# Half of the w2 ring's loads move from the GpSimd queue to the sync queue

## The edit

Of the eight w2 pieces of a half, those with an even number stay on the GpSimd queue; those with an odd number are issued by the sync engine, with semaphores of their own (yp0 to yp7). Their waits are the same as before. They are emitted at the same place in the code, and so stand in the sync queue ahead of the f_xn load and the w1ring loads of the chunk.

```diff
                "gp0", "gp1", "gp2", "gp3", "gp4", "gp5", "gp6", "gp7",
+               "yp0", "yp1", "yp2", "yp3", "yp4", "yp5", "yp6", "yp7",
...
-                    @block.gpsimd
-                    def _(g, e=e, hh=hh, kcg=kcg, up=up, slot=slot):
-                        if up >= W2SLOTS:
-                            wg.need(g, tok_t_w2free[up - W2SLOTS])
-                        wg.need(g, tok_cast_w2[e])
-                        tok_g_w2p[up] = D["gp%d" % slot].inc(g.dma_start(
...
+                    if up % 2 == 0:
+                        @block.gpsimd
+                        def _(g, e=e, up=up, slot=slot, dst=dst, src=src):
+                            if up >= W2SLOTS:
+                                wg.need(g, tok_t_w2free[up - W2SLOTS])
+                            wg.need(g, tok_cast_w2[e])
+                            tok_g_w2p[up] = D["gp%d" % slot].inc(
+                                g.dma_start(dst, src))
+                    else:
+                        @block.sync
+                        def _(y, e=e, up=up, slot=slot, dst=dst, src=src):
+                            if up >= W2SLOTS:
+                                wy.need(y, tok_t_w2free[up - W2SLOTS])
+                            wy.need(y, tok_cast_w2[e])
+                            tok_g_w2p[up] = D["yp%d" % slot].inc(
+                                y.dma_start(dst, src))
```

More of the change, by code:

```diff
@@ L839, in emit_w2_pieces @@
                     slot = up % W2SLOTS
-                    @block.gpsimd
-                    def _(g, e=e, hh=hh, kcg=kcg, up=up, slot=slot):
-                        if up >= W2SLOTS:
-                            wg.need(g, tok_t_w2free[up - W2SLOTS])
-                        wg.need(g, tok_cast_w2[e])
-                        tok_g_w2p[up] = D["gp%d" % slot].inc(g.dma_start(
[L847 to L851, removed]
+                    dst = bass.AP(w2ring, slot * KCG * MMW,
+                                  [[W2SLOTS * KCG * MMW, P], [1, KCG * MMW]])
+                    src = bass.AP(w2c,
+                                  ((e * NH + hh) * NKCG + kcg) * P * KCG * MMW,
+                                  [[KCG * MMW, P], [1, KCG * MMW]])
+                    if up % 2 == 0:
[14 more added lines that the diff above has]
+                                y.dma_start(dst, src))
             SLOTS_TOTAL = max(1, NCH * (NCOB + NH))
```

## The program it belongs to

```python
xn = _layernorm(x, axis=-1)
x = x + attn(xn, Wk, Wv, Wo, gate, freqs) + ffn(xn, gate_w, w1, b1, w2, b2)
# attn
k_real = xn @ Wk;  v = xn @ Wv
k = exp(1j * k_real * 10);  rotors = exp(1j * t * freqs)
out_pos   = real(cumsum(v * rotors) * conj(rotors)) / sqrt(t + 1)
out_assoc = real(cumsum(v * conj(roll(k, 1))) * k)  / sqrt(t + 1)
attn = (out_pos * g_pos + out_assoc * g_assoc) @ Wo
# ffn: all tokens, DM = 1024, D_FF = 4096, 8 experts
for e in range(8):
    h = gelu(xn @ w1[e] + b1[e])
    y = h @ w2[e] + b2[e]
    out += where(argmax(router) == e, expert_w, 0) * y
```

## Where the time went without the edit

| | us |
|---|---|
| time before, median of 2 runs | 5958.22 (5851.97 to 6064.47) |
| profiled execution, its own time | 5781.99 |
| its span, slowest core (0) | 5780.4 |
| its span, fastest core | 5715.0 |
| PE busy | 4162.6 (72%) |
| ACT busy | 1747.8 (30%) |
| DVE busy | 1429.3 (25%) |
| POOL busy | 435.2 (8%) |
| mean granted clock, core 0 | 0.916 |

### One profiled run, no edit

One profiled execution on the slowest core, in us unless ns is written; L12 is line 12 of the kernel. 1 busy time (PEld: TensorE's weight loads), 2 busy tenths in 40 slices (PEclk: granted clock), 3 DMA queues, 4 the chain that ended last, 5 costly groups with the idle time before them and its releaser, 6 DMA issues.

```text
span 5780.4 us, 52359 instructions; the slowest of 8 cores (5715.0 to 5780.4 us)
## 1 busy us (share of the span) xinstructions
PE 4162.6 (72%) x18224; PEld 1852.8 (32%) x18224; DVE 1429.3 (25%) x2651; ACT 1747.8 (30%) x2240; POOL 435.2 (8%) x727
## 2 busy tenths in 40 slices
PE   1022297778778777887788777877888877987782
PEld 0012133333333333333333333333333333333331
DVE  2133211211222222122212332023321323123231
ACT  1011123433333333332423342233322333233330
POOL 1000000000000000001000100001000100010000
PEclk9999988899989989998899889988999989998996
DMA  5966654544435444549364944565456745483333
GB/s 78 114 108 100 118 156 117 153 134 146 128 124 159 134 126 138 150 124 203 117 174 131 207 135 143 155 132 159 139 151 146 206 115 164 136 205 122 123 117 120
DMA packets 371632, 810.03 MB, mean 140 GB/s; under 512 B 71080, under 2 KB 246440, under 8 KB 337584
## 3 DMA queue, kind: packets, MB, share of 16 engines
q0 software_dynamic: 226624, 409.01, 32.6%
q1 hardware_dynamic: 144752, 397.69, 21.1%
HBM read 930.36 MB, written 157.29 MB: 188 GB/s over the span
## 4 chain that ended last, share of the span: by engine, by line
PE 57%; ACT 18%; DVE 10%; DMA 8%; issue 5%; DVEq 1%; ACTq 0%; SPq 0%; POOLq 0%
PE f_y L982 27%; PE f_h L921 23%; ACT L116 8%; DMA w1ring<-w1c 4%; ACT f_h L116 3%; DMA ln_x<-xfh 2%; PE a_kv L638 2%; PE a_kv L633 2%; DVE accf L116 1%; ACT a_bnt L116 1%; DVE ln_stg L116 1%; ACT a_bnp L116 1%; DMA o_x<-xown 1%; DVE a_bth L116 1%; DVE a_bph L116 1%
## 5 line engine op out<-in xcount | busy, mean ns | idle before, releaser
L921 PE MATMUL f_h<-f_xn,w1ring 128*128 128x512 bf16 x8192 | 1968.0, 400 | 879.2 <-ACT f_h L116 772.0
L982 PE MATMUL f_y<-f_w,f_h 128*128 128x512 bf16 x8192 | 1796.0, 382 | 54.0 <-DVE accf L116 50.2
L116 ACT ACT_TABLE_LOAD x432 | 554.3, 1283 | 3033.0 <-PE f_h L921 1499.8
L921 PEld LDWEIGHTS f_h<-f_xn,w1ring 128*128 128x128 bf16 x8192 | 814.8, 102 | 2019.1 <-issue 1225.4
L982 PEld LDWEIGHTS f_y<-f_w,f_h 128*128 128x128 bf16 x8192 | 804.1, 98 | 1039.8 <-issue 112.7
L116 ACT ACTIVATE f_h<-f_h,b_s 128x512 bf16<-128x512 f32 x1024 | 703.8, 687 | 765.4 <-PE f_h L921 738.6
L116 DVE SCALAR_TENSOR_TENSOR accf<-f_y,se_tm,accf 128x512 bf16<-128x512 f32 x224 | 168.2, 751 | 1278.8 <-PE f_y L982 1258.2
L116 DVE TENSOR_SCALAR a_tA<-a_bnp 128x512 f32<-128x512 f32 x64 | 27.4, 427 | 1619.1 <-ACT a_bnt L116 1619.1
L846 POOL DMA_DIRECT2D f_w<-w2c x512 | 273.3, 550 | 1910.0 <-PE f_y L982 1765.6
L414 PE MATMUL ln_tr<-ident_s,ln_xn 128*128 128x128 f32 x256 | 62.1, 424 | 390.8 <-DVE ln_xn L116 390.8
L116 DVE TENSOR_TENSOR_SCAN a_cb<-a_p,carries,consts 128x512 f32<-128x512 f32 x256 | 328.6, 1284 | 27.6 <-DVE a_p L116 1.4
(11 more groups left out here) (69 smaller groups left out, 1428.3 us busy)
## 6 DMA issues: line engine op xcount, KB each, us to landing
f_w<-w2c POOLq DMA_DIRECT2D x512, 512.0 KB, 4.3
w1ring<-w1c SPq DMA_DIRECT2D x256, 1024.0 KB, 6.3
w1c<-w POOLq DMA_DIRECT2D x64, 1024.0 KB, 15.9
w2c<-w POOLq DMA_DIRECT2D x128, 512.0 KB, 14.3
f_xn<-xnscr SPq DMA_DIRECT2D x32, 1024.0 KB, 11.6
a_wk<-wkc SPq DMA_DIRECT2D x64, 256.0 KB, 6.7
a_wv<-wvc SPq DMA_DIRECT2D x64, 256.0 KB, 7.2
ln_x<-xfh SPq DMA_DIRECT2D x16, 512.0 KB, 5.4
```

Of the source, the lines that this page charges most:

```text
L116: ins = fn(*a, **k)
L921: ins = t.matmul(hps[ctg % NHPS][:, 0:FCH], w1ring[:, slot * KT * W1CO + kt * W1CO + ct * P: slot * KT * W1CO + kt * W1CO + (ct + 1) * P], ...
L982: ins = t.matmul(yps[tt][:, 0:MMW], hsb[:, kc * FCH + tt * P: kc * FCH + (tt + 1) * P], w2ring[:, slot * KCG * MMW + k2 * MMW: slot * KCG ...
```

## Timing with the edit

The kernel now needs 12.1% more time.

The changed kernel is slower: the ratio of its time to that of the kernel before is 1.1215, with a 95% interval of 1.1173 to 1.1256. Its median over 11 runs is 6833.84 us (6458.79 to 6973.98), and that of the kernel before over 10 runs is 5815.84 us (5748.01 to 6353.69).

The account below looks back on a forecast made before the run. PE sets the end, its two feed-forward matmul groups busy 3764 of 5780 us. Boundaries +480, expert starts +475, attention weights +50 and give-backs of some 120 sum to +885 on about 5850: 6740 us predicted, range 6450 to 6980.

Parts of the forecast that it names:

- The cause: Sync queue: moved w2 pieces, waiting for f_y or casts, hold back f_xn and w1ring behind them; slower, 97%.
- That w2 loads cost nothing before: Before f_y: of 54.0 us that PE idles, 50.2 end with DVE, so w2 loads cost at most 3.8 us.
- ordinary boundaries, gap and restart: At 26 chunk boundaries PE waits 16 us for f_xn and w1ring, plus 2.5 us at a lower clock: 480 us.
- starts of experts 3 to 7: At these experts' first chunks, 15 forced w2 casts hold f_xn and w1ring: 95 us with the loads, five times, 475 us.
- attention weights: Attention weights held behind pieces that wait for the first half's f_y add an estimated 50 us.
- the two give-backs together: Attention work that ACT does in the new gaps, and w1ring waits that vanish, give back some 120 us.
- the ordinary gap: At a chunk boundary PE waits for f_xn (11.6 us) and w1ring (6.3 us); partly overlapped, 16 us.
- The restart: After each of 26 boundary gaps PE restarts at a lower clock, costing 2.5 us more.
- The long gaps: At the first chunk of experts 3 to 7 PE stands still during casts and loads: 95 us, five times.

## Afterwards

### Why the prediction was right, and which terms were off

**The cause was right.** The prediction was that the moved loads would hold back others in their new queue. They did: the moved w2 loads brought two waits into the sync queue, ahead of the load of the next chunk's input (f_xn) and of its w1 loads: for the last f_y matmul of the chunk before, and at five expert starts for the casts of w2. TensorE's waiting for w1 loads (w1ring) rose from 107.1 to 777.0 us. With those two waits put on f_xn alone, and so on all that stands behind it, and no load moved, the kernel took 6324 to 6339 us against 5777 of the kernel before; the changed kernel takes 6459 to 6477. With the first half's moved loads kept on the sync queue but emitted behind the chunk's last w1 load, it took 5812 to 5820 us, though the queue carried the same bytes. Order makes the loss, and traffic does not. The Trainium skill's page "DMA: Bandwidth & Descriptors", section "Anatomy of one DMA — SWDGE (gpsimd) path", says that "any semaphore wait happens on the issuing sequencer before dispatch". That section is on the GpSimd queue; the trace shows the same for the sync queue: it waits 480.3 us for the casts in the changed kernel, and at an ordinary boundary it issues f_xn 0.37 us after the piece that was waiting for f_y.

**That w2 loads cost nothing before was right.** f_y idled 54.0 us before, 50.2 of it for VectorE, and 51.9 us after, all for VectorE. There was nothing to gain, and GpSimd's smaller busy time (298.7 us against 435.2) moved nothing.

**The sum.** The forecast was +885 us on about 5850, which is 15%; the ratio measured is 1.1215, and the profiled span grew by 695.5 us. The forecast time of 6740 us is not far from the median of 6834 us, but that is luck: of the runs behind the ratio the changed kernel takes 6459 to 6477 us, at the low edge of the forecast range (6450 to 6980), and the growth, which is what was argued for, was forecast a quarter too large (885 against 695.5). The terms beside what the two profiles show (those of the slowest cores, 0 before and 7 after; "ordinary" are the 26 chunk boundaries other than the starts of the experts 3 to 7):

| Term | forecast, us | measured, us |
|---|---|---|
| ordinary boundaries, gap and restart (26, that of expert 2 among them) | +480 | +295 in gaps |
| starts of experts 3 to 7 | +475 | +435 |
| attention weights | +50 | +42 |
| PE busy longer, all in all | in the first line | +29 |
| w1ring waits away from the boundaries | | -60 |
| waits of f_h for ACT | | -51 |
| the two give-backs together | -120 | -111 |
| sum | +885 | +690 of 695.5 |

**The term that was off is the ordinary gap, by the overlap of two loads.** The prediction took 11.6 us for f_xn and 6.3 us for the w1ring load behind it, let them overlap a little, and put the gap at 16 us, with 2.5 us more for a restart at a lower clock. At the 25 ordinary boundaries other than that of expert 2, f_xn landed 7.4 us after its issue and the w1ring load, issued about 0.5 us behind it, 9.6 us after its own; both were there 10.0 us after the issue of f_xn (medians). They overlap almost wholly. 23 of these boundaries show gaps of 5.7 to 18.1 us, 259.5 us in all, 11 us on average. At the other two, matmuls of the attention's output projection ran in the meantime and TensorE had no gap; the start of expert 2, where three casts were outstanding, shows 35.3 us. The restart was put about right: 16 matmuls of f_h took 5.65 us after a gap against 3.62 without, and over all chunks these first 16 took 178.8 us against 119.2, some 2 us a gap. That PE's busy time grew by 29 us only (4191.5 against 4162.6) is partly the choice of cores: core 7 alone grew by 64 us, from 4127.6 to 4191.5.

**The long gaps were sized nearly right.** Forecast were five of 95 us; measured were 87.05, 88.58, 86.33, 86.63 and 86.30 us. Most of each is the 15 forced casts, 66 to 69 us on the profiled core. On the core profiled before they took 79 to 105 us beside the w1 loads, but on other cores of that run as little as 51. Over all eight cores and the five expert starts they averaged 77 us before, 62 in the changed kernel and 52 with the two bare waits. They are shorter without the w1 loads, but the last two differ with no w1 load beside the casts of the same core in either, so that something else counts as well.

**What the two waits leave out.** With both waits but no moved load, the five gaps came to 350 us; with the first half's loads moved as well they came to 436 us, and to 435 with all. Half of these 85 us goes with the four 512 KB pieces issued ahead of f_xn: from the sync queue's first issue to f_h passed 18.5 to 19.7 us in the changed kernel against 9.1 to 11.4 without them, 43 us over the five. The other half lies in how long the casts took: 337 us in all on the profiled core of the changed kernel against 294 on that of the other (core 3, profiled there, shows 336 in the changed kernel). The eight cores began the casts of expert 3 within 26 us of each other in the changed kernel and within 65 us in the other, each by the time since its own first instruction, so that they may have shared memory bandwidth less there. No run tested this, and it stays open.

**Attention weights.** Moving only the second half's loads gave 5820 to 5828 us, 43 to 50 more than the one run of the kernel before beside it, and PE waited 48.6 us, eight times, for weights that stood behind a load waiting for the first half's f_y. The forecast was 50.

### What to carry to other kernels

Before a load goes to another issuing queue, list what stands behind it there and what it waits for: everything behind it inherits its wait. Here a load that was never late made one late that had been issued 72 us ahead. If a queue must be shared, emit the load that waits longest behind those needed first; the first half's loads placed after the last w1 load, with the rest as in the changed kernel, cost 0.6 to 0.7% (against one run of the kernel before) instead of 12%.

### What the runs showed of the hardware

Windows of the changed kernel around the start of expert 3 and around an ordinary boundary (stretch, its length, busy us of PE, PE's weight loads, DVE, ACT and POOL with instructions, then granted clock, DMA busy share, GB/s):

```profile
2660.00:2680.00 20.00, 20.00 (x94) 9.11 (x93) 11.90 (x21) 5.25 (x7) 0.00 (x0) 1.00 0.00 1
2681.00:2767.00 86.00, 0.00 (x0) 0.00 (x0) 0.89 (x2) 0.00 (x0) 12.79 (x19) 0.51 0.99 168
2682.00:2749.00 67.00, 0.00 (x0) 0.00 (x0) 0.00 (x0) 0.00 (x0) 9.77 (x14) 0.51 1.01 117
2750.00:2767.00 17.00, 0.00 (x0) 0.00 (x0) 0.00 (x0) 0.00 (x0) 1.69 (x4) 0.50 1.01 385
2768.00:2790.00 22.00, 20.75 (x87) 8.53 (x86) 0.00 (x0) 10.72 (x13) 0.00 (x0) 0.92 0.41 136
3253.50:3264.00 10.50, 0.56 (x3) 0.06 (x1) 1.37 (x2) 0.00 (x0) 0.00 (x0) 0.64 0.89 299
```

- While PE stood still for 86 us the granted clock was 0.51, so nearly all of the stretch was at 1.2 GHz; in the 22 us after it, it was 0.92. The Trainium skill's page "TensorE: Matmul & The Clock Gate", Part 1, gives an idle array the 1.2 GHz level and a busy one 2.4 GHz; the trace agrees. The mean granted clock of the run fell from 0.916 to 0.877, which is 4%, while PE's busy time rose by 0.7% between the profiled cores and by 1.5% on core 7: a mean that counts idle time is not a price.
- While the casts ran alone (2682 to 2749 us) the DMA engines were busy throughout (1.01) at 117 GB/s; in the plain loads that followed (2750 to 2767 us) they moved 385 GB/s at the same share. The 117 GB/s count the bfloat16 bytes written (15 casts of 512 KB are the 7.87 MB counted); the float32 read is twice that. The casts went in packets under 2 KB, all 7920 of them, and half of the loads' packets were larger (1181 of 2365), so these rows do not part the cast from the packet size. A share of busy time says little of the bytes moved.
- The same 512 KB piece landed in 3.8 us from the sync queue and in 4.1 us from the GpSimd queue (medians of the changed kernel). With the first half's moved pieces emitted behind the last w1 load these were 5.8 and 4.5, with only the second half's moved 4.4 and 5.2: neither queue is the faster one in all of them.
